# Causal attention scores on 64 array rows with keys stored twice, and the mask of the maximum pass added by VectorE

## What was changed

The keys are stored twice on all 128 partitions, each copy with the heads of one parity set to zero (`parity` is a 0/1 column), so that 64 partitions (two heads) with one head zeroed serve a score matmul. Score matmuls use the 64 rows of their head's half. The maxima take the heads in the order 2, 3, 0, 1, and X comes after the second S. The mask matmul is left out; VectorE's `tensor_tensor_reduce` adds the mask and takes the maximum, and writes the masked scores to one of two buffers. The zeroing of `kz` by GpSimd goes.

```diff
 NEG = -1e30
+HALF = 2 * R
 NPS = 4
...
-MAXIMA = [(s, i, c, h) for s in range(NS) for c in range(s + 1) for i in range(SUP) for h in range(G)]
+UH = (2, 3, 0, 1)
+MAXIMA = [(s, i, c, h) for s in range(NS) for c in range(s + 1) for i in range(SUP) for h in UH]
...
         scores = [x for x in m if x[0] == "S"]
-        scores[3:3] = [x for x in m if x[0] == "X"]
+        scores[2:2] = [x for x in m if x[0] == "X"]
         a.sort(key=lambda x: x[0] != "N")
...
         yield item, c.copy()
+
+
+def rows_of(h):
+
+    return slice(h // 2 * HALF, (h // 2 + 1) * HALF)
...
         ident = sb("ident", [P, P])
-        identb = sb("identb", [P, P], BF16)
-        maskb = sb("maskb", [P, P], BF16)
+        cmask = sb("cmask", [P, W])
+        masked_scores = [sb(f"masked_scores{n}", [P, W]) for n in range(2)]
+        parity = sb("parity", [P, 2])
         wqkv_sb = sb("wqkv_sb", [P, 3 * D])
...
         vg = sba("vg", [P, T, G, R])
-        kz = sba("kz", [P, G, S], F32R)
+        kz = sba("kz", [P, 2, S], F32R)
         qT = [sba(f"qT{n}", [P, W], F32R) for n in range(2)]
...
             pool.memset(ident[:], 0.0).then_inc(consts, 1)
-            pool.memset(identb[:], 0.0).then_inc(consts, 1)
-            pool.memset(maskb[:], 0.0).then_inc(consts, 1)
-            pool.wait_ge(consts, 4)
-            for m in (ident, identb):
-                pool.affine_select(out=m[:], in_=m[:], compare_op=ALU.not_equal, fill=1.0, base=0,
-                                   pattern=[[-1, P]], channel_multiplier=1).then_inc(consts, 1)
-
-            pool.affine_select(out=maskb[:], in_=maskb[:], compare_op=ALU.is_ge, fill=NEG, base=0,
+            pool.memset(cmask[:], 0.0).then_inc(consts, 1)
+            pool.wait_ge(consts, 3)
+            pool.affine_select(out=cmask[:, W - P:W], in_=cmask[:, W - P:W], compare_op=ALU.is_ge, fill=NEG, base=0,
+                               pattern=[[-1, P]], channel_multiplier=1).then_inc(consts, 1)
+            pool.affine_select(out=ident[:], in_=ident[:], compare_op=ALU.not_equal, fill=1.0, base=0,
                                pattern=[[-1, P]], channel_multiplier=1).then_inc(consts, 1)
...
             pool.tensor_tensor(rstd[:], var[:], mhalf[:], ALU.pow).then_inc(pow_done, 1)
-            pool.memset(kz[:].bitcast(F32), 0.0).then_inc(consts, 1)
...
                             c = args[0]
-                            for h in range(G):
-                                rows = slice(h * R, (h + 1) * R)
-                                last = act.activation(kz[rows, h, c * W:(c + 1) * W], tp[rows, :], ACT.Copy)
+                            for k in range(2):
+                                last = act.activation(kz[:, k, c * W:(c + 1) * W], tp, ACT.Identity, scale=parity[:, k:k + 1])
                         else:
...
+            for h in range(G):
+                for k in range(2):
+                    v.memset(parity[h * R:(h + 1) * R, k:k + 1], 1.0 if h % 2 == k else 0.0).then_inc(par_ready, 1)
             for t in range(T):
                 if t % SUP == 0:
                     v.wait_ge(ld_x[t // SUP], 16)
                 v.bn_stats(stats[:, t, :], x_in[:, t, :]).then_inc(st_done, 1)
+            v.wait_ge(par_ready, 2 * G)
             v.wait_ge(st_done, T)
...
                         width = W if c < s else (i + 1) * P
-                        if i == h == c == 0 and (s >= 2 or nxt):
+                        if i == c == 0 and h == UH[0] and (s >= 2 or nxt):
                             v.wait_ge(max_ready, count(n, "M", -1))
                             v.sem_inc(passed, 1)
                         v.wait_ge(mx_full, count(n, "U"))
-                        v.tensor_reduce(out=mpart[s % 2][:, i, h, c:c + 1], in_=smax[BANK[MAXIMA.index(args)]][:, 0:width],
-                                        axis=AX, op=ALU.max).then_inc(mx_free, 1)
+                        bank = smax[BANK[MAXIMA.index(args)]]
+                        if c < s:
+                            v.tensor_reduce(out=mpart[s % 2][:, i, h, c:c + 1], in_=bank,
+                                            axis=AX, op=ALU.max).then_inc(mx_free, 1)
+                        else:
+                            v.sem_inc(passed, 1)
+                            if MAXIMA.index(args) > 1 or nxt:
+                                v.wait_ge(mx_free, count(n, "U", -1))
+                                v.sem_inc(passed, 1)
+                            v.tensor_tensor_reduce(out=masked_scores[MAXIMA.index(args) % 2][:, 0:width], in0=bank[:, 0:width], in1=cmask[:, W - width:W],
+                                                   scale=1.0, scalar=NEG, op0=ALU.add, op1=ALU.max,
+                                                   accum_out=mpart[s % 2][:, i, h, c:c + 1]).then_inc(mx_free, 1)
                     if on_vector(kind, args):
                         c = args[0]
                         v.wait_ge(at_full, count(n, "turn"))
-                        for h in range(G):
-                            rows = slice(h * R, (h + 1) * R)
-                            last = v.tensor_copy(kz[rows, h, c * W:(c + 1) * W], tp[rows, :])
+                        for k in range(2):
+                            last = v.tensor_scalar(kz[:, k, c * W:(c + 1) * W], tp, parity[:, k:k + 1], None, ALU.mult)
                         last.then_inc(at_free, 1)
...
                         m = MAXIMA.index(args)
-                        if i == h == 0 and c in (0, s):
+                        if i == 0 and h == UH[0] and c in (0, s):
                             pe.wait_ge(at_free, count(n, "turn", 1))
                         earlier = 0 if items is pre else PRE_N["U"]
                         if n["U"] + earlier > BEFORE[m]:
                             pe.wait_ge(mx_free, (g * NE) * G + (earlier + n["U"] + 1 - BEFORE[m]))
-                        q = qT[s % 2][:, i * P:(i + 1) * P]
+                        q = qT[s % 2][rows_of(h), i * P:(i + 1) * P]
                         bank = smax[BANK[m]]
                         if c < s:
-                            pe.matmul(bank, q, kz[:, h, c * W:(c + 1) * W], start=True, stop=True).then_inc(mx_full, 1)
+                            pe.matmul(bank, q, kz[rows_of(h), h % 2, c * W:(c + 1) * W], start=True, stop=True).then_inc(mx_full, 1)
                         else:
                             wide = (i + 1) * P
-                            pe.matmul(bank[:, 0:wide], q, kz[:, h, c * W:c * W + wide], start=True, stop=False)
-                            pe.matmul(bank[:, wide - P:wide], identb[:], maskb[:], start=False, stop=True).then_inc(mx_full, 1)
+                            pe.matmul(bank[:, 0:wide], q, kz[rows_of(h), h % 2, c * W:c * W + wide], start=True, stop=True).then_inc(mx_full, 1)
                     if kind == "S":
...
                             pe.wait_ge(exp_done, count(n, "S", -BEFORE[k]))
-                        pe.matmul(sT[BANK[k]][:, 0:W - off], kz[:, h, b * P:(b + 1) * P], qmT[QM[s]][:, off:W],
+                        pe.matmul(sT[BANK[k]][:, 0:W - off], kz[rows_of(h), h % 2, b * P:(b + 1) * P], qmT[QM[s]][rows_of(h), off:W],
                                   start=True, stop=True).then_inc(st_full, 1)
```

More of the change, by code:

```diff
@@ L126, in first_of @@
     def first_of(s, c=0):
-        return min(p for p, us in maxima.items() if ("U", (s, 0, c, 0)) in us)
+        return min(p for p, us in maxima.items() if ("U", (s, 0, c, UH[0])) in us)
     for s in range(NS):
@@ L333, in build @@
         consts = sem("consts")
+        par_ready = sem("par_ready")
         dve = sem("dve")
@@ L472, in attention @@
                                            pattern=[[0, G], [1, P]], channel_multiplier=-1).then_inc(masked, 1)
-            pool.wait_ge(consts, 14)
+            pool.wait_ge(consts, 11)
             pool.wait_ge(ld_c, 16 * 4)
@@ L549, in _ @@
             act.wait_ge(ld_w, 16 * 10)
+            act.wait_ge(par_ready, 2 * G)
             act.wait_ge(shift_ready, 1)
@@ L935, in _ @@
                 pe.sem_inc(c, 1)
-            pe.wait_ge(consts, 8)
+            pe.wait_ge(consts, 5)
             pe.wait_ge(ld_w, 16 * 10)
```

## The computation

```python
q = q * cos + _rotate_half(q) * sin            # (1, 16, 2048, 8)
k = k * cos + _rotate_half(k) * sin
scores = jnp.einsum('bhqd,bhkd->bhqk', q, k) / math.sqrt(hd)
causal = jnp.triu(jnp.ones((S, S), dtype=bool), k=1)
scores = jnp.where(causal[None, None], -jnp.inf, scores)
attn = jax.nn.softmax(scores, axis=-1)
attn_out = jnp.einsum('bhqk,bhkd->bhqd', attn, v)
```

## Where the time went without the edit

| | before |
|---|---|
| measured time | 936.16 us |
| span of the profiled execution | 931.5 us |
| TensorE busy | 853.5 us (92%) |
| VectorE busy | 655.7 us (70%) |
| ScalarE busy | 544.5 us (58%) |
| GpSimd busy | 206.7 us (22%) |
| TensorE in the chain that ended last | 77% |

### Its profile

The page is one execution under the profiler, slowest core; times in us unless marked ns, Lnnn a source line. Parts: engine busy times, 40 slices in busy tenths (PEclk is TensorE's granted clock), DMA queues, the critical chain, the costliest instruction groups (busy, mean ns, idle before and its releaser), DMA issues.

```text
span 931.5 us, 15983 instructions
## 1 busy us (share of the span) xinstructions
PE 853.5 (92%) x4432; PEld 514.4 (55%) x4432; DVE 655.7 (70%) x1268; ACT 544.5 (58%) x1071; POOL 206.7 (22%) x291
## 2 busy tenths in 40 slices
PE   2658999999999999999999999888699999999997
PEld 1335555455555455454555554356577677676675
DVE  2999887387785577683778872146877777777776
ACT  2302766766576767576667668633355555655653
POOL 7362020102111001201010101176702212112112
PEclk9769999999999999999999999979599999999999
DMA  4000000000000000000000000032000000000001
GB/s 98 1 0 1 1 1 2 1 1 2 3 2 1 1 1 1 4 1 1 2 1 1 1 1 1 1 117 70 23 1 1 0 0 0 0 0 0 0 0 45
DMA packets 15048, 9.06 MB, mean 10 GB/s; under 512 B 4128, under 2 KB 14848, under 8 KB 14976
## 3 DMA queue, kind: packets, MB, share of 16 engines
q1 hardware_dynamic: 12768, 7.39, 2.9%
q10 hardware_dynamic: 2208, 0.80, 0.4%
HBM read 7.14 MB, written 1.05 MB: 9 GB/s over the span
## 4 chain that ended last, share of the span: by engine, by line
PE 77%; DVE 10%; issue 6%; ACT 4%; POOL 1%; DMA 1%; DVEq 1%; SPq 0%; ACTq 0%; POOLq 0%
PE ps L1022 15%; PE ps L970 14%; PE ps L1009 9%; PE ps L1135 8%; PE ps L1012 6%; PE ps L1104 5%; PE ps L1106 5%; PE ps L1105 5%; DVE mpart L762 3%; PE ps L996 3%; PE ps L1013 2%; PE ps L1062 2%; ACT probs L610 2%; PE ps L1125 2%; ACT kz L599 1%
## 5 line engine op out<-in xcount | busy, mean ns | idle before, releaser
L762 DVE TENSOR_REDUCE mpart<-ps 128x1 f32<-128x512 f32 (+3 forms) x640 | 355.1, 605 | 84.5 <-PE ps L1009 43.1
L610 ACT ACTIVATE probs<-ps 128x512 f32<-128x512 f32 (+3 forms) x640 | 302.3, 542 | 146.0 <-PE ps L1022 144.4
L1022 PE MATMUL ps<-qmT,kz 128*128 128x512 f32 (+3 forms) x640 | 245.2, 408 | 15.0 <-ACT probs L610 7.8
L1022 PEld LDWEIGHTS ps<-qmT,kz 128*128 128x128 f32 x640 | 118.3, 191 | 86.0 <-ACT probs L610 69.4
L1009 PE MATMUL ps<-kz,qT 128*128 128x512 f32 x384 | 161.8, 426 | 2.2 <-DVE mpart L762 0.7
L970 PE MATMUL ps<-probs,vg 128*32 128x512 f32 (+3 forms) x1280 | 149.9, 541 | 1.3 <-ACT probs L610 1.1
L471 POOL TENSOR_SCALAR_AFFINE_SELECT probs<-probs 128x512 f32<-128x512 f32 x64 | 40.6, 635 | 351.0 <-ACT probs L610 351.0
L1009 PEld LDWEIGHTS ps<-kz,qT 128*128 128x128 f32 x384 | 72.1, 188 | 70.1 <-DVE mpart L762 60.2
L900 DVE TENSOR_TENSOR h_lo<-hexp,h_hi 128x512 fp32r<-128x512 f32 (+1 forms) x108 | 89.1, 828 | 26.5 <-ACT h_hi L639 26.5
L651 ACT ACTIVATE gate<-ps 128x512 f32<-128x512 f32 (+1 forms) x108 | 63.8, 594 | 61.1 <-PE ps L1106 61.1
L917 DVE TENSOR_TENSOR hexp<-gate,ps 128x512 f32<-128x512 f32 (+1 forms) x108 | 74.2, 687 | 34.9 <-PE ps L1106 20.2
(11 more groups left out here) (141 smaller groups left out, 885.3 us busy)
## 6 DMA issues: line engine op xcount, KB each, us to landing
wgu<-in_L_ffn_Wg SPq DMA_DIRECT2D x9, 176.0 KB, 2.3
wgu<-in_L_ffn_Wu SPq DMA_DIRECT2D x9, 176.0 KB, 2.5
wdn<-in_L_ffn_Wd SPq DMA_DIRECT2D x9, 128.0 KB, 2.5
x_in<-in_L_attn_x SPq DMA_DIRECT2D x4, 256.0 KB, 4.4
out<-attn SPq DMA_DIRECT2D x4, 256.0 KB, 2.5
w_sb<-in_L_attn_W ACTq DMA_DIRECT2D x2, 256.0 KB, 4.9
wdn<-in_L_ffn_Wd SPq DMA_DIRECT2D x9, 48.0 KB, 2.6
wqkv_sb<-in_L_attn_Wqkv ACTq DMA_DIRECT2D x1, 192.0 KB, 3.4
```

The lines of the kernel that those rows point to most:

```text
L610: act.activation(probs[k % NPS][:, h, off:W], sT[BANK[k * G + h]][:, 0:W - off], ACT.Exp, scale=SCALE).then_inc(exp_done, 1)
L762: v.tensor_reduce(out=mpart[s % 2][:, i, h, c:c + 1], in_=smax[BANK[MAXIMA.index(args)]][:, 0:width], axis=AX, op=ALU.max).then_inc(mx_fre ...
L1022: pe.matmul(sT[BANK[k]][:, 0:W - off], kz[:, h, b * P:(b + 1) * P], qmT[QM[s]][:, off:W], start=True, stop=True).then_inc(st_full, 1)
```

## Expected

TensorE was taken to bound attention, with VectorE the limit after the change: a group takes 122 us, 15 less, 45 in three loop passes, plus perhaps 6 in the last group; 936 - 51 = 885 us, 8 in 10 between 858 and 914.

## Timing with the edit

Slower: a run takes 7.0% more time than it did.

The changed kernel takes 1001.06 us, the median of five runs (999.2 to 1035.73), against 936.16 us before: a ratio of 1.0703 with a 95% interval from 1.0677 to 1.0728. The ratio and its interval are taken over the three faster runs (999.2 to 1001.06 us, clock 0.853 to 0.86). The kernel is slower by 7%, and outside the stated range. The execution profiled took 1017.71 us, one of the two longest of the five; its mean granted clock is 0.84, and it was 0.858 in a run of 999.2 us. In the kernel before the mean is 0.961.

A forecast was written before the change was run, and what follows sets the result against it.

The forecast's parts named there:

- The clock stays at full: Attention, TensorE: unstated assumption; durations were taken at full granted clock, with no term for a fall.
- TensorE is the limit, and a score matmul costs 0.446 us of it: Attention: TensorE busy 134.8 of 140 us; a full step needs 2.9 us of it instead of 4.6.
- Matmuls of different halves run together: Attention: a score matmul of one half overlaps a maxima matmul of the other, four pairs at 0.446 us a step.
- The mask matmuls free about 15 us a group: Attention, TensorE: the 256 mask matmuls go, 60.7 us in all, about 15 a head group.
- The forecast of about 900 us for halves that do not overlap: Whole kernel: without overlap only the mask matmuls are saved, two engines stay nearly full, time about 900 us.
- VectorE pays about 10 us a group for the fused instruction: Attention: 64 diagonal reductions a group each add 0.08 us for output, 0.08 for accumulator, 0.07 for semaphores: 10 us.
- The way to slower that I had named, half pace on VectorE: Attention: fused add-and-maximum at half pace, 0.35 us more for each of 256, about 955 us; slower overall 0.06.
- Shorter key copies save 1 us a group: Attention, VectorE: shorter key copies take 1 us off the 10 us added in a group.

The follow-up runs named there:

- run 17: Not a label: the words are "a run 17 us longer than the median", the profiled execution of the changed kernel, 1017.71 us.

## Looking back

### Why the prediction was wrong

The changed kernel took 1001.06 us where 885 had been forecast. The main cause is TensorE's clock: score matmuls over 64 rows instead of 128 let it fall to 1.2 GHz for long stretches of attention. The clean pair is that of four key copies, the mask added by VectorE, and 64 or 128 rows, with nothing else different: 1020.82 us with 64 rows (991.5 in the shortest run) and 944.03 with 128.

Attention runs in 160 steps, each of four second-pass score matmuls with the maxima and the value product between them, and equal steps can be compared. Of this pair, the 64-row kernel was profiled in its run of 991.5 us. Where its clock was lowered, 31 steps took 139.5 us, against 93.9 with 128 rows at full clock; 124 steps at full clock in both took 396.7 and 393.9. The 45.6 us of the first are nearly all of the 47.8 us by which the two spans differ. In the changed kernel, profiled in a run of 1017.71 us, 52 steps with a lowered clock took 257.4 us against 168.2 in the kernel before, and 105 steps at full clock 318.3 against 327.8. How busy TensorE was does not tell the two clocks apart: from 70 to 600 us of the span it was busy for 500 us in the changed kernel, at a mean clock of 0.79, and for 499 us in the kernel of 944.03 us with 128 rows, at 0.97.

Two steps of the prediction failed. The clock was left at full without a reason, which turned a gain into a loss, and a score matmul was priced at its time from start to end, which is why the gain itself was not there. One by one:

- The clock stays at full. Never written down as a step, but every duration in the sum was taken at full clock, and what a fall would cost was put at nothing. It cost 89 us in the 52 steps above, in a run 17 us longer than the median. It should have been among the risks, since the change halves the rows in use on the engine whose clock is granted.
- TensorE is the limit, and a score matmul costs 0.446 us of it. Wrong, and the step on which the gain rested. 0.446 us is the mean time from start to end, and two matmuls are in flight: the kernel before starts one every 0.23 us. A full step of eight and a value product holds TensorE for about 8 x 0.23 + 1.07 = 2.9 us, not 4.6, and one with a fifth maximum for 3.1, in a step that lasts 3.30 us. VectorE was already near its limit there, with five reductions in 3.08 us. TensorE's 96% was a count of time with something in flight. So the overlap of halves had little to give, and gave nothing: 396.7 us with 64 rows against 393.9 with 128, in the same 124 steps at full clock.
- Matmuls of different halves run together. Right: starts 0.01 us apart stand in the trace. The Trainium skill, TensorE: Matmul & The Clock Gate, section "The mechanism", states this for different row groups; by that the trace agrees. But 100 of 213 neighbours in a loop pass share a half, because the maxima do not come four to a step.
- The mask matmuls free about 15 us a group. Mis-sized. Left out with nothing in their place they give 14.4 us in the whole kernel (934.02 to 919.64), not 60.7. Each lasts 238 ns, but the score matmul behind it starts 0.04 us after it. The forecast of about 900 us for halves that do not overlap leaned on the same 60.7 us.
- VectorE pays about 10 us a group for the fused instruction. About right in size as far as it was measured. The instruction runs at the reduction's pace (690 against 685 ns at 512 columns) and adds an 83 ns accumulator read, 5 us a group; the kernel with 128 rows and the mask on VectorE took 24.4 us more than the one without any mask, 6 a group, though the order of heads and items differs between these two as well. The way to slower that I had named, half pace on VectorE, did not happen.
- Shorter key copies save 1 us a group. Right for VectorE, but ScalarE makes most of the copies, and its share was put at nothing: 28.2 us before and 15.2 after. Of the 318.3 against 327.8 us at full clock, ten steps behind such copies account for 44.3 against 32.1. It is the one gain of the change that the traces show.

The Trainium skill, TensorE: Matmul & The Clock Gate, puts falls of the clock down to TensorE going idle between bursts (section "HAM oscillation — how this bites in real kernels"). By that rule a kernel that keeps TensorE occupied holds full clock. With all score matmuls on rows 0 to 63, so that none overlapped, TensorE was busy for 98% of 384 us and ran at 1.2 GHz throughout, in 1291.9 us. Here the measurement decides: occupied time did not hold the clock up, and with 128 rows it was held with 93% (130.82 of 140 us, clock 0.98, in the kernel of 944.03 us).

What stays open: what in a 64-row matmul lets the clock fall, and which mixture of 64-row, 128-row and paired matmuls holds the clock. In 128-row kernels the clock stays up through the steps that hold no maxima; 64-row kernels kept it there in some passes and lost it in others. Running only those steps over 128 rows, and the rest over 64, gave 999.09 us against 1020.82 us with overlapping spreads. With 64 rows and the mask matmul kept on TensorE the kernel took 1153.83 us, and why its clock is lower still was not tried.

### What to carry to other kernels

Before a change takes work off an engine, read the distance between starts of its back-to-back instructions, not their mean duration and not the busy share: a 96% busy TensorE here had matmuls two deep and little to give. Using fewer rows of the array saved nothing by itself here, and it cost the clock, so look at the granted clock of the first trace after any change that shrinks the rows, and try the same kernel with all rows (here with zeros in the others) before keeping it. When two streams are to be paired on different halves, let the order guarantee the pairing.

### What the runs showed of the hardware

- With score matmuls on 64 rows of one half only, the granted clock was 0.50 for all of attention (96 to 960 us of the span) although TensorE was busy for 377.78 of 384 us. With 128 rows, most of them multiplying zeros, it was 0.94 to 1.00.
- The 64-row kernels scatter: 991.5 to 1037.21 us over four runs, with mean clocks from 0.884 to 0.831. The same kernel with 128 rows stayed within 943.7 to 944.46 us.
- At full clock 128-row matmuls of 512 columns start 0.23 us apart; two on different halves start within 0.01 us of each other. At half clock matmuls on the same half start 0.43 us apart, and a lowered clock lengthened 52 steps of the changed kernel by a factor of 1.53 (168.2 to 257.4 us), not two, while a step that allows no overlap went from 3.30 to 6.00 us.
- VectorE's add-and-maximum into an accumulator, with one operand in PSUM, takes 690 ns at 512 columns where the plain maximum takes 685, and 83 ns more to read the accumulator.
